# A decoder layer on one core: a new order of its stages on four engines, and another table of filler matmuls

## The chip, the cores and the metric

The program runs on one core of a Trainium2 chip. A core has a matrix engine (TensorE, PE in the profile, with PEld for its weight loads), a vector engine (DVE), a scalar engine for activation functions (ACT), a general one (POOL) and queues of DMA transfers, issued here by SyncE (SP). The engines run side by side, each through its own fixed list of instructions, and wait for one another at semaphores. The metric is the device time of one execution in microseconds; before the change it is 1631.66 us, the median of 3 runs (1631.18 to 1633.02).

## The reference

The input is x (4 sequences of 1024 tokens, 256 channels) and a context of 64 tokens for each sequence, all in float32. One decoder layer is computed from three parts:

```python
# 1. recurrent attention: layer norm, projections, a rotation scan, short causal convolutions,
#    then for each of 16 heads a state of 16 x 16 that is carried over the tokens:
Sd = gt[..., None, None] * Sst
kS = jnp.einsum('bhk,bhkv->bhv', kt, Sd)
Snew = Sd + jnp.einsum('bhk,bhv->bhkv', kt, bt[..., None] * (vt - kS))
ot = jnp.einsum('bhk,bhkv->bhv', qt, Snew)
# ... rms norm of ot, times silu(gate), output projection, residual
# 2. differential cross attention to the context: scores, softmax, two value sums subtracted, residual
# 3. depthwise convolution, pointwise silu, then all 8 experts weighted by a top-2 router,
#    rms norm, a small gelu feed-forward, sum
```

## The kernel before

The 1024 tokens are cut into 8 blocks of 128 tokens (x 4 sequences, so 512 columns). The state of part 1 is carried from block to block, and inside a block over 8 chunks of 16 tokens. The program is a software pipeline with ten turns, `i` from -1 to 8 (`turns`, L365 on). In turn `i` three blocks are worked on at once: the input projections of block `i+1`, the recurrent attention of block `i`, and parts 2 and 3 of block `i-1`. Turn -1 has only the first of these, turn 0 the first two, turn 7 the last two, turn 8 the last one. Turns 1 to 6 have all three and are called the steady turns here.

What order an engine works in is written out by hand in the table `ORDER`, one list of stages for each engine. A `+` before a stage means block `i+1`, a `-` block `i-1`, no sign block `i`. The numbers behind the name are its index. One list serves all turns, and a stage that a turn doesn't have is passed over. Nothing is scheduled by a planner.

The stages that matter here, on PE unless said otherwise:

- `sum.0` to `sum.3` open a turn: sums of squares for the l2 norms, of what ACT squared (`sq`).
- `turn1` transposes the input block into bank 7; `rot`, `unrot`, `cond`, `gate`, `db` and `proj.0` to `proj.7` are its projections. All of them use PSUM bank 7, so each waits until ACT or DVE has emptied the one before.
- `sc`, `pt`, `pv` are the cross attention in eight units `u`: scores, transposes of the probabilities (`pt.2u`, `pt.2u+1`), value sums. `pt` and `pv` share PSUM bank 6. ACT copies each `pt` out, DVE (`av`) takes each `pv` out. `pt.2u` waits for `av.(u-1)`.
- `z.c`, `d1.c`, `cs.c`, `co.c` are the recurrence of chunk `c`, many small matmuls on parts of the array, with DVE's `zc`, `m`, `s`, `o` between them and POOL's `dec`.
- `moe.0` to `moe.31` are the experts (512 columns each) with ACT's silu behind them, DVE's `acc` after that. They have slack and fill the recurrence.
- `mo`, `turn6`, `ffd`, `ffu` are the end of part 3; `onorm`, `wo` the end of part 1. After `wo.1` come DVE's `x1` and `spread`, ACT's `spread` and `sq.0`, and then `sum.0` of the next turn.
- `silu.0` to `silu.2` on ACT are silu of the convolved q, k, v, and in `silu.2` of the gate too. POOL's `bv` needs `silu.2`; the next turn's `sq` needs them.

`KEEP` is a second table: at the stages that it names, PE first runs so many filler matmuls of the identity with itself (128 x 128, L1440), whose result nobody reads. Its keys are the turn (1 stands for all steady turns), the sign, the stage and its index. In turns above 0 the fillers write bank 7, so `keep` (L1434) first waits until whoever last used bank 7 has been read; the variable `emptied`, set by every stage that writes bank 7, says which event that is. In the profile each filler is two records.

Of the kernel before, what the change touches and what calls it, by code (L numbers as in the profile page):

```python
# [105 lines left out]
def steps(words):  # L106

    out = []
    for word in words.split():
# [11 lines left out]
        -pt.13 +db -pv.6 +proj.0 -turn3.0 -pt.14 +proj.1 -pt.15 -wp.0 z.0 -pv.7 +proj.2 -turn4.0 z.1 cs.0.0 +proj.3
        -turn3.1 cs.0.1 z.2 -wp.1 +proj.4 z.3 d1.1 -pw.0 +proj.5 co.0.0 -turn4.1 co.0.1 cs.1.0 -router.0 cs.1.1 -moe.0
        z.4 d1.2 +proj.6 co.1.0 -moe.1 co.1.1 cs.2.0 -pw.1 cs.2.1 +proj.7 -moe.2 z.5 d1.3 -moe.3 co.2.0 -router.1
        co.2.1 cs.3.0 -moe.4 cs.3.1 -moe.5 z.6 d1.4 -moe.6 -moe.7 co.3.0 -moe.8 co.3.1 cs.4.0 -moe.9 cs.4.1 -moe.10
        -moe.11 -moe.12 -moe.13 -moe.14 -moe.15 -moe.16 -moe.17 z.7 d1.5 -moe.18 -moe.19 co.4.0 -turn5.0 co.4.1 cs.5.0
# [2 lines left out]
        co.7.1 -ffd.0 -turn6.1 -ffu.0 onorm.0 onorm.1 wo.0 -ffd.1 -ffu.1 wo.1'''),
    "dve": steps('''
        spread -ln2.0.0 +ln1.0 -ln2.0.1 +ln1.1 dsel -ln2.1.0 norm.0 -ln2.1.1 gsub norm.1 norm.2 norm.3 -max.0 -max.1  # L130
        am.0 -av.0 am.1 -max.2 -av.1 +turn1 am.2 +rot.0 -max.3 am.3 -av.2 +rot.1 solve.0 -max.4 -av.3 +unrot.0
        +unrot.1 -max.5 solve.1.0 solve.1.1 solve.2.0 solve.2.1 solve.3.0 -av.4 -anorm.0.0 solve.3.1 solve.4.0
        solve.4.1 solve.5.0 solve.5.1 -anorm.0.1 -max.6 -av.5 solve.6.0 solve.6.1 solve.7.0 +cond solve.7.1 solve.8.0
        -max.7 solve.8.1 solve.9.0 solve.9.1 +db solve.10.0 -av.6 solve.10.1 solve.11.0 solve.11.1 solve.12.0
        solve.12.1 solve.13.0 solve.13.1 solve.14.0 solve.14.1 solve.15 +beta -wp.0 -ln3.0.0 zc.0 -ln3.0.1 -av.7 m.0
        -anorm.1.0 zc.1 -anorm.1.1 -dconv.0 s.0 zc.2 +conv.0 -wp.1 -ln3.1.0 zc.3 m.1 -ln3.1.1 -x1T.0 o.0 s.1 zc.4 m.2
        -dconv.1 +conv.1 o.1 s.2 zc.5 -x1T.1 m.3 o.2 s.3 zc.6 m.4 -top.0 -top.1 -acc.0 -acc.1 -acc.2 -acc.3 -acc.4 o.3
        s.4 -acc.5 -acc.6 -acc.7 zc.7 m.5 +conv.2 o.4 s.5 -acc.8 -acc.9 -acc.10 -acc.11 -acc.12 -acc.13 -acc.14 m.6
        o.5 s.6 -acc.15 m.7 -hnorm.0 o.6 s.7 -hnorm.1 o.7 onorm.0 onorm.1 -ffu.0 -ffu.1 x1'''),
    "act": steps('''  # L140
        spread sq.0 sq.1 -ln2.0 sq.2 +ln1 rs.0 +turn1 rs.1 -ln2.1 -turn2.0 sq.3 -turn2.1 rs.2 -qx.0 rs.3 gexp kx.0
        kx.1 dexp -qx.1 -max.0 vturn -pt.0 -pt.1 kx.2 kx.3 -max.1 kx.4 kx.5 -pt.2 -pt.3 kx.6 kx.7 -max.2 -pt.4 -pt.5
        -max.3 -pt.6 -pt.7 +gate.0 -max.4 -pt.8 -pt.9 +gate.1 +cond.0 -max.5 -asq.0 -anorm.0 -pt.10 -pt.11 +cond.1
        -max.6 -pt.12 -pt.13 -max.7 mkq.0 +proj.0 -turn3.0 -pt.14 mkq.1 +proj.1 -pt.15 -ln3.0 +db mkq.2 -asq.1 +proj.2
        -anorm.1 -turn4.0 -turn3.1 +proj.3 mkq.3 +blog +proj.4 -ln3.1 -pw.0 -turn4.1 mkq.4 +proj.5 mkq.5 +silu.0
        +proj.6 -moe.0 mkq.6 -moe.1 -pw.1 -moe.2 -moe.3 -moe.4 -moe.5 -top -moe.6 -moe.7 -moe.8 +proj.7 -moe.9 -moe.10
        -moe.11 -moe.12 -moe.13 -moe.14 +silu.1 mkq.7 -moe.15 -moe.16 -moe.17 -moe.18 -moe.19 -turn5.0 +silu.2 -moe.20
        -moe.21 -moe.22 -moe.23 -moe.24 osq.0 -moe.25 -moe.26 -moe.27 -moe.28 -moe.29 -moe.30 -moe.31 -hnorm.0
        -turn5.1 -turn6.0 -hnorm.1 -ffd.0 -turn6.1 osq.1 onorm.0 onorm.1 -ffd.1'''),
# [1761 lines left out]
```

How the kernel before makes its waits and increments, by code:

```python
    def wait(self, step=None):  # L92
        step = self.count if step is None else step
        self.eng.wait_ge(self.sem, self.i * self.per + step if self.per else step)
# [290 lines left out]
        @block.sync  # L386
# [11 lines left out]
            load_weights(["cin"], ld_cin)
            load_scratch(ramp, "ramp", ld_ramp)
            sp.dma_start(bias_row, biases[:, :]).then_inc(ld_b, 16)
            load_weights(["dw", "ctrl"], ld_proj)
            for n, name in enumerate(("wk", "wv", "ctx")):
                load_scratch(stage[:, 512 * n:512 * n + 512], name, ld_ctx)
            load_scratch(stage[:, 2048:3072], "ctxd", ld_ctx)
            load_weights(["wo", "ffu"], ld_rest)
            sp.wait_ge(su["split"], 1)
            for n in range(3):
                sp.dma_start(bias3[n:n + 1, :].rearrange("o (p n) -> o p n", p=NBR), bias_part[n]).then_inc(ld_b3, 16)
# [7 lines left out]
            def store(n):  # L419
                sp.wait_ge(ev["done"].sem, ev["done"].at(n, 2))
                sp.dma_start(rows(out, n).rearrange("b p d -> p b d"), ot[:, :, :]).then_inc(x_out.sem, 16)
# [1 line left out]
            def load_residual(i):  # L424
                sp.wait_ge(ev["tinv"].sem, ev["tinv"].at(i))
                load(xres, xres_in, i)
# [1 line left out]
            def values(i):  # L429
                sp.wait_ge(ev["vt_sb"].sem, ev["vt_sb"].at(i, 2))
                if i:
                    sp.wait_ge(v_in.sem, v_in.at(i - 1, 64))
                    sp.wait_ge(ev["r"].sem, ev["r"].at(i - 1, 8))
# [26 lines left out]
                def fin(name, ins):  # L461
                    ins.then_inc(ev[name].sem, 1)
```

## Time and profile before

| what | value |
|---|---|
| median of the runs shown | 1631.66 us |
| the profiled execution's own time | 1631.66 us |
| its span from first to last instruction | 1629.9 us |
| PE busy | 1526.6 us (94% of the span) |
| DVE busy | 1220.2 us (75%) |
| ACT busy | 845.6 us (52%) |
| POOL busy | 204.8 us (13%) |
| chain that ended last, by engine | PE 77%, DVE 17%, ACT 3% |

The page has the busy share of each engine in 40 slices of the span; PE stands at 9 tenths or more in nearly all of them, and so does its granted clock, save in the first slices. A filler counts as busy. So PE's busy share says how full its list is, not how much of it is needed: what a turn really waits for has to be read from the timeline, where an idle time stands in brackets behind the instruction that it delayed, with what released it.

### The profile page before, as it was taken

The numbers are of one execution on the slowest core, as the hardware profiler recorded it, in microseconds if no ns is written. First come the engines' busy times: TensorE is split into PE (matmuls) and PEld (weight loads), VectorE is DVE, ScalarE is ACT, GpSimd is POOL, SyncE is SP. The second block draws the span as 40 slices with busy tenths as digits, with TensorE's granted clock in tenths as the row PEclk, the third lists the DMA queues.
The fourth block names the chain that finished last, engine by engine and source line by source line (L and its number), as shares of the span: only waits on it lengthen the run. The fifth ranks groups of instructions, "written<-read, shape, count | busy, mean of one in ns | idle before, by whom it ended". The sixth has DMA issues, their size and how long they took to land.

```text
span 1629.9 us, 39565 instructions
## 1 busy us (share of the span) xinstructions
PE 1526.6 (94%) x16532; PEld 1040.2 (64%) x16598; DVE 1220.2 (75%) x3201; ACT 845.6 (52%) x1612; POOL 204.8 (13%) x212
## 2 busy tenths in 40 slices
...
DMA packets 20217, 31.75 MB, mean 19 GB/s; under 512 B 1480, under 2 KB 17864, under 8 KB 19784
## 3 DMA queue, kind: packets, MB, share of 16 engines
...
## 4 chain that ended last, share of the span: by engine, by line
PE 77%; DVE 17%; ACT 3%; issue 3%; DVEq 0%
PE bank L1781 15%; PE bank L1518 7%; PE bank L1729 6%; PE bank L1397 6%; PE four L1590 4%; PE bank L1440 4%; PE bank L1719 4%; PE bank L1520 3%; PE bank L1422 3%; PE bank L1705 3%; PE four L1642 2%; PE four L1609 2%; PE four L1658 2%; PE bank L1429 2%; PE four L1422 2%
## 5 line engine op out<-in xcount | busy, mean ns | idle before, releaser
L1781 PE MATMUL bank<-w_sb,cs 128*128 128x512 f32 x512 | 257.8, 614 | 0.1
L791 ACT ACTIVATE cs<-bank 128x512 f32<-128x512 f32 x128 | 76.2, 595 | 203.5 <-remote 130.3
L510 POOL TENSOR_TENSOR decayed<-state,pk 128x512 f32<-128x512 f32 x64 | 69.7, 1090 | 716.4 <-DVE state L1165 716.4
L1440 PE MATMUL bank<-c_sb 128*128 128x128 f32 x1070 | 141.1, 286 | 5.3 <-DMA c_sb<-in_consts 5.3
L1440 PEld LDWEIGHTS bank<-c_sb 128*128 128x128 f32 x1070 | 134.4, 200 | 17.7 <-issue 10.9
L1729 PE MATMUL bank<-vx_sb,cs 128*128 128x136 f32 x1024 | 136.7, 286 | 8.1 <-ACT cs L745 8.1
L745 ACT COPY cs<-bank 128x512 f32<-128x512 f32 x128 | 74.9, 585 | 127.0 <-PE bank L1719 127.0
L1345 DVE SCALAR_TENSOR_TENSOR cs<-cs,rwt 128x256 f32<-128x256 f32 x224 | 117.9, 526 | 26.9 <-ACT cs L791 14.8
L1729 PEld LDWEIGHTS bank<-vx_sb,cs 128*128 128x128 f32 x1024 | 125.7, 192 | 17.0 <-ACT cs L745 11.6
L1781 PEld LDWEIGHTS bank<-w_sb,cs 128*128 128x128 f32 x512 | 89.5, 189 | 73.0 <-issue 64.1
L1518 PE MATMUL bank<-hT,w_sb 128*128 128x512 f32 x256 | 124.4, 608 | 9.1 <-ACT pre L595 6.2
L1719 PE MATMUL bank<-c_sb,cs 128*128 128x128 f32 x512 | 81.2, 281 | 22.4 <-ACT cs L745 14.7
L738 ACT ACTIVATE cs<-cs 128x1024 f32<-128x1024 f32 x64 | 67.4, 1052 | 63.8 <-DVE cs L1243 63.8
L1238 DVE TENSOR_REDUCE pkc<-bank 128x8 f32<-128x512 f32 x128 | 82.7, 682 | 21.1 <-PE bank L1705 20.9
L1037 DVE SCALAR_TENSOR_TENSOR qkv<-pre,l_sb,qkv 128x512 f32<-128x512 f32 x144 | 97.5, 746 | 0.0
L1243 DVE TENSOR_TENSOR cs<-bank,pkc 128x512 f32<-128x512 f32 x128 | 81.9, 681 | 20.7 <-PE bank L1719 20.7
L1165 DVE SCALAR_TENSOR_TENSOR state<-four,c_sb,decayed 128x128 f32<-128x128 f32 x256 | 71.9, 344 | 31.7 <-PE four L1642 29.4
L1719 PEld LDWEIGHTS bank<-c_sb,cs 128*128 128x128 f32 x512 | 55.6, 141 | 59.6 <-issue 48.7
L545 ACT ACT_TABLE_LOAD x66 | 84.7, 1283 | 1.2
L1705 PE MATMUL bank<-kbx,cs 32*128 32x256 f32 x512 | 83.6, 400 | 0.2 <-ACT cs L733 0.2
L1397 PE MATMUL bank<-cs,w_sb 128*128 128x256 f32 (+1 forms) x320 | 80.1, 389 | 0.4 <-DVE cs L1290 0.4
L1148 DVE SCALAR_TENSOR_TENSOR shared<-four,c_sb 128x256 f32<-128x256 f32 x128 | 55.5, 475 | 32.8 <-PE four L1609 32.5
...
## 6 DMA issues: line engine op xcount, KB each, us to landing
...
```

What stands on the lines that cost most here:

```text
L545: nc.scalar.preload_act_table_set(name)
L1037: ins = stt(dst, pre[:, n % 4, :, t:TB + t], L("conv", 4 * n + t, 4 * n + t + 1), dst, ALU.mult, ALU.add)
L1238: step.append(link(red(mx[:, a, :], sc[a], AX.X, ALU.max)))
L1243: fin("psub", tt(prob[:, 4 * a:4 * a + 4, :, :].rearrange("p h f n -> p f h n"), sc[a].rearrange("p (f h) n -> p f h n", f=2), mx[:, a, :] ...
L1345: ins = stt(comb[:, b, :], src, wgt, comb[:, b, :], ALU.mult, ALU.add)
L1397: last = mm(dst, lhs(k), rhs(k), start=k == 0, stop=k == n - 1)
L1440: mm(bank[7 if i > 0 else 6][:, 0:P], ident, ident, start=True, stop=True)
L1518: last = mm(dst, ctrl[:, k, cc:cc + P], hT[:, k, :], start=k == 0, stop=False)
L1705: last = mm(bank[4 + a][:, 256 * f:256 * f + 256], qx[r:r + 32, f, b * TB:b * TB + TB], kbx[r:r + 32, f, b, :], start=True, stop=True)
L1719: last = nc.tensor.transpose(bank[6][:, h * P:h * P + P], prob[:, 4 * n + h, :, :].rearrange("p f n -> p (f n)"), ident)
L1729: last = mm(bank[6][:, 34 * h:34 * h + 136], probT[:, h, :], vx_sb[:, at:at + 136], start=True, stop=True)
L1781: mm(dst, x1T[:, k, b * TB:b * TB + TB], ew[:, k, ep * 512:ep * 512 + 512], start=k == 0, stop=False)
```

## The change

Three things are changed. The lists in `ORDER` for PE, DVE, ACT and POOL are in another order (the same stages on each). `KEEP` has other places and counts: 535 fillers in all before, 281 now; in turns -1, 0, each steady turn, 7 and 8 there were 84, 117, 25, 74 and 110, and now there are 87, 78, 0, 36 and 80. And `keep` no longer asks who last used bank 7: it waits for the last projection of block `i`, which ran in the turn before; this will do only in turns that have no block `i+1`.

```diff
 ORDER = {
     "pe": steps('''
-        sum.0 sum.1 decay sum.2 +turn1.0 -turn2.0 +turn1.1 grow -turn2.1 -qx.0 sum.3 -sc.0.0 -qx.1 -sc.0.1 vturn raw.0
+        sum.0 sum.1 decay sum.2 +turn1.0 +turn1.1 -turn2.0 grow -turn2.1 -qx.0 sum.3 -sc.0.0 -qx.1 -sc.0.1 vturn raw.0
...
     "pool": steps('''
         spread kx.0 kx.1 kx.2 kx.3 scale.0 kx.4 scale.1 kx.5 kx.6 scale.2 kx.7 scale.3 scale.4 scale.5 scale.6 scale.7
-        dec.0 dec.1 dec.2 dec.3 dec.4 dec.5 +bv dec.6 -ffd.0 dec.7 -ffd.1'''),
+        dec.0 dec.1 dec.2 dec.3 dec.4 dec.5 dec.6 -ffd.0 dec.7 -ffd.1 +bv'''),
...
-            emptied = [None]
-
             def keep(i, count):
 
                 if count and i > 0:
-                    name, *at = emptied[0]
-                    pe.wait_ge(ev[name].sem, ev[name].at(*at))
+                    pe.wait_ge(ev["pre_sb"].sem, ev["pre_sb"].at(min(i, NI - 1), 8))
                 for _ in range(count):
                     mm(bank[7 if i > 0 else 6][:, 0:P], ident, ident, start=True, stop=True)
...
                     fin("turn1_ps", last)
-                    emptied[0] = ("turn1_v" if k else "turn1_a", i)
```

The same line goes from every other stage that writes bank 7. The line numbers of the changed kernel are 5 to 15 lower than those before.

In the middle of a steady turn PE's list stood so before (L1719 is `pt.12` and then `pt.13`, L1440 the fillers, L1530 to L1403 `db`, of which the first of four equal parts stands here, L1729 `pv.6`, L1518 and L1520 `proj.0`, L1429 `turn3.0`):

```order
L1705 MATMUL bank<-kbx,cs 128x256 x4
L1719 MATMUL bank<-c_sb,cs 128x128 x4
L1440 MATMUL bank<-c_sb 128x128 x2
L1719 MATMUL bank<-c_sb,cs 128x128 x4
L1530 MATMUL bank<-w_sb,hT 128x32 x2
L1531 MATMUL bank<-w_sb,rotb 128x32
L1403 MATMUL bank<-bias,ones 128x32
...
L1729 MATMUL bank<-vx_sb,cs 128x136 x8
L1518 MATMUL bank<-hT,w_sb 128x512 x2
L1520 MATMUL bank<-rotb,w_sb 128x512
L1429 MATMUL bank<-c_sb,cs 128x128 x4
```

And so it stands now (L1704 is `pt`, L1516 to L1398 `db`, L1505 and L1507 `proj.0`, L1714 `pv.6`, L1424 `turn3.0`):

```order
L1690 MATMUL bank<-kbx,cs 128x256 x4
L1704 MATMUL bank<-c_sb,cs 128x128 x4
L1516 MATMUL bank<-w_sb,hT 128x32 x2
L1517 MATMUL bank<-w_sb,rotb 128x32
L1398 MATMUL bank<-bias,ones 128x32
...
L1704 MATMUL bank<-c_sb,cs 128x128 x4
L1505 MATMUL bank<-hT,w_sb 128x512 x2
L1507 MATMUL bank<-rotb,w_sb 128x512
L1714 MATMUL bank<-vx_sb,cs 128x136 x8
L1424 MATMUL bank<-c_sb,cs 128x128 x4
```

`db` has moved between the two transposes, the two fillers are gone, and `proj.0` stands ahead of `pv.6`.

At the end of a steady turn PE's list was this (L1397 `ffd`, L1429 `turn6.1`, L1440 fillers, L1820 `ffu`, L1665 `onorm`, L1415 `wo.0`, L1422 `wo.1`, L1543 `sum.0` of the next turn):

```order
L1397 MATMUL bank<-cs,w_sb 64x256 x2
L1429 MATMUL bank<-c_sb,cs 128x128 x4
L1440 MATMUL bank<-c_sb 128x128 x4
L1820 MATMUL bank<-w_sb,cs 128x256 x2
L1665 MATMUL four<-spare,c_sb 128x512 x2
L1415 MATMUL four<-bias,ones 128x512 x2
L1397 MATMUL bank<-cs,w_sb 64x256 x2
L1440 MATMUL bank<-c_sb 128x128 x11
L1820 MATMUL bank<-w_sb,cs 128x256 x2
L1422 MATMUL four<-w_sb,kn 128x256 x8
L1440 MATMUL bank<-c_sb 128x128 x8
L1543 MATMUL four<-rota,c_sb 128x512
```

It is this now (L1392 `ffd`, L1424 `turn6.1`, L1650 `onorm`, L1410 `wo.0`, L1805 `ffu`, L1417 `wo.1`, L1528 `sum.0`):

```order
L1392 MATMUL bank<-cs,w_sb 64x256 x2
L1424 MATMUL bank<-c_sb,cs 128x128 x4
L1650 MATMUL four<-spare,c_sb 128x512 x2
L1410 MATMUL four<-bias,ones 128x512 x2
L1805 MATMUL bank<-w_sb,cs 128x256 x2
L1392 MATMUL bank<-cs,w_sb 64x256 x2
L1805 MATMUL bank<-w_sb,cs 128x256 x2
L1417 MATMUL four<-w_sb,kn 128x256 x8
L1528 MATMUL four<-rota,c_sb 128x512
```

All 23 fillers of this place are gone, and `ffu.0` has moved behind `wo.0`.

On ACT the same place was this before (L811 the gelu of `ffd.1`, L645 `spread`, L631 `sq.0`):

```order
L545 ACT_TABLE_LOAD
L811 ACTIVATE cs<-bank,l_sb 64x256
L545 ACT_TABLE_LOAD
L645 ACTIVATE lgc<-edb 128x64
L631 ACTIVATE rota<-qkv 128x512
```

And now (L806 the gelu, L613 and L615 `silu.2`, L640 `spread`, L626 `sq.0`):

```order
L540 ACT_TABLE_LOAD
L806 ACTIVATE cs<-bank,l_sb 64x256
L540 ACT_TABLE_LOAD
L613 ACTIVATE qkv<-qkv 128x512 x2
L615 ACTIVATE sgs<-sgs 128x1024
L540 ACT_TABLE_LOAD
L640 ACTIVATE lgc<-edb 128x64
L626 ACTIVATE rota<-qkv 128x512
```

`silu.2` has moved from the middle of the turn to its very end, with one load of a function table more.

## Rows read from the trace of the kernel before

**Rows 1.** Stretches, one for each turn: start:end, us, busy time of each engine, PEclk
```profile
0.00:90.30 90.30, 62.18 (x273) 39.15 (x273) 45.04 (x140) 29.78 (x44) 3.10 (x6) 0.91 0.27 103
90.30:225.20 134.90, 121.76 (x1716) 87.84 (x1716) 90.86 (x225) 56.37 (x114) 23.22 (x25) 0.94 0.07 17
225.20:408.20 183.00, 177.19 (x1980) 117.88 (x1989) 148.63 (x391) 104.26 (x201) 25.57 (x27) 1.00 0.06 16
408.20:592.80 184.60, 178.76 (x1979) 119.45 (x1988) 148.56 (x391) 104.20 (x201) 25.50 (x27) 0.99 0.06 16
...
1327.90:1490.50 162.60, 153.03 (x1952) 110.92 (x1960) 123.89 (x324) 84.03 (x166) 22.44 (x24) 1.00 0.06 15
1490.50:1629.90 139.40, 121.53 (x714) 91.54 (x715) 68.48 (x178) 49.88 (x90) 2.53 (x2) 0.99 0.01 5
```

**Rows 2.** The fillers in the page's groups: records, busy us, mean ns of one
```profile
L1440 PE MATMUL bank<-c_sb 128*128 128x128 f32 x1070 | 141.1, 286 | 5.3 <-DMA c_sb<-in_consts 5.3
```

**Rows 3.** Timeline, PE, end of a steady turn: start us, duration, line, records, idle before
```profile
950.88 2.72 PE L1440 MATMUL bank<-c_sb 128*128 128x128 f32 x22
953.43 1.03 PE L1820 MATMUL bank<-w_sb,cs 128*128 128x256 f32 x4
954.30 3.62 PE L1422 MATMUL four<-w_sb,kn 128*128 128x256 f32 x16
957.75 1.95 PE L1440 MATMUL bank<-c_sb 128*128 128x128 f32 x16
960.21 1.13 PE L1543 MATMUL four<-rota,c_sb 128*128 128x512 f32 x2 [0.51 <-ACT rota L631]
```

**Rows 4.** Timeline, ACT, the same turn: silu.2, then the turn's end
```profile
921.51 1.29 ACT L618 ACTIVATE qkv<-qkv 128x512 f32<-128x512 f32 x2 [1.48 <-DVE qkv L1037]
922.71 1.04 ACT L620 ACTIVATE sgs<-sgs 128x1024 f32<-128x1024 f32 x1
...
951.31 1.28 ACT L545 ACT_TABLE_LOAD   x1
952.61 0.47 ACT L811 ACTIVATE cs<-bank,l_sb 64x256 f32<-64x256 f32 x1
...
959.38 0.26 ACT L645 ACTIVATE lgc<-edb 128x64 f32<-128x64 f32 x1 [5.00 <-DVE edb L1069]
```

**Rows 5.** Timeline, PE, cross attention in a steady turn
```profile
839.77 0.63 PE L1719 MATMUL bank<-c_sb,cs 128*128 128x128 f32 x4 [0.21 <-DVE cs L1256]
...
841.16 0.63 PE L1719 MATMUL bank<-c_sb,cs 128*128 128x128 f32 x4 [0.32 <-ACT cs L745]
...
844.34 2.10 PE L1729 MATMUL bank<-vx_sb,cs 128*128 128x136 f32 x16
...
849.29 0.60 PE L1719 MATMUL bank<-c_sb,cs 128*128 128x128 f32 x4
```

**Rows 6.** Timeline, DVE: the last instruction of av.6
```profile
847.50 0.29 DVE L1256 TENSOR_TENSOR cs<-cs 128x128 f32<-128x128 f32 x1
```

**Rows 7.** Timeline, PE: two experts before small tiles, and two before more experts
```profile
901.51 1.98 PE L1781 MATMUL bank<-w_sb,cs 128*128 128x512 f32 x4
903.64 0.46 PE L1658 MATMUL four<-shared,rq 32*64 32x64 f32 x16
...
929.32 1.88 PE L1781 MATMUL bank<-w_sb,cs 128*128 128x512 f32 x4
...
931.25 1.88 PE L1781 MATMUL bank<-w_sb,cs 128*128 128x512 f32 x4
```

**Rows 8.** Stretches ahead of and under a lower clock, columns as in rows 1
```profile
199.80:203.40 3.60, 1.41 (x56) 1.06 (x50) 3.39 (x8) 0.00 (x0) 0.84 (x1) 1.00 0.02 5
476.50:479.90 3.40, 3.40 (x18) 3.40 (x18) 1.85 (x6) 2.65 (x5) 0.00 (x0) 0.50 0.02 5
```

**Rows 9.** Timeline, PE, first turns: rot.1 at the half clock, fillers at the half clock
```profile
29.66 3.52 PE L1397 MATMUL bank<-hT,w_sb 128*128 128x512 f32 x4 [4.28 <-DVE rota L992]
...
184.26 5.49 PE L1440 MATMUL bank<-c_sb 128*128 128x128 f32 x24
```

More of the change, by code:

```diff
@@ L121 @@
[L121 to L125, printed above, removed]
@@ L140 @@
-    "act": steps('''
[L141 to L149, printed above, removed]
+        -sc.3.1 raw.6 -pt.4 +rot.0 -pt.5 raw.7 -pv.2 +rot.1 -sc.4.0 -sc.4.1 -pt.6 +gate.0 -pt.7 d1.0 -pv.3 -sc.5.0
@@ new lines @@
+        -sc.5.1 +unrot -pt.8 -pt.9 +gate.1 -pv.4 -sc.6.0 -sc.6.1 -pt.10 +cond -pt.11 -pv.5 -sc.7.0 -sc.7.1 -pt.12 +db
+        -pt.13 +proj.0 -pv.6 -turn3.0 -pt.14 +proj.1 -pt.15 -wp.0 -pv.7 z.0 +proj.2 -turn4.0 z.1 cs.0.0 +proj.3
+        -turn3.1 cs.0.1 z.2 -wp.1 +proj.4 -pw.0 z.3 d1.1 +proj.5 co.0.0 co.0.1 cs.1.0 -turn4.1 cs.1.1 -router.0 -moe.0
+        z.4 d1.2 +proj.6 co.1.0 co.1.1 cs.2.0 -moe.1 cs.2.1 -pw.1 -moe.2 -moe.3 +proj.7 z.5 d1.3 -router.1 co.2.0
+        co.2.1 cs.3.0 -moe.4 cs.3.1 -moe.5 -moe.6 -moe.7 z.6 d1.4 -moe.8 -moe.9 co.3.0 -moe.10 -moe.11 -moe.12 co.3.1
```

73 lines of the change are left out of this document (36 added, 37 removed).

## The prediction

> **What bounds the kernel now.** I read the turns first [rows 1]: turns -1 and 0 take 90.3 and 134.9 us, turn 7 162.6, turn 8 139.4, and a steady turn 183.0 or 184.6; with six of these from 225.2 to 1327.9, 1102.7 us or two thirds of the span hang on what one steady turn does. PE is busy 177.2 of the 183.0 us there, DVE 148.6, ACT 104.3. So the work on PE's list bounds a steady turn, and only two things can shorten it: fillers that stand on the path, and gaps.
>
> Then the fillers. The page counts 1070 records, 141.1 us [rows 2], which looks like a large gain when 254 of the 535 go. What one costs is its pace: 8 fillers stand between 957.75 and their end, 22 records between 950.88 and 953.43, so 2.55 / 11 = 0.23 us each [rows 3]. 254 x 0.23 is 58 us, and that is the gain only if none of them stood where PE would have waited anyway.
>
> Last the timeline at the places where the fillers stand. At the turn's end 8 fillers run from 957.75 and PE still idles 0.51 us for ACT's `sq` [rows 3]; ACT's `spread` before it had idled 5.00 us for DVE [rows 4], which waited for `wo.1`. That is a chain of `wo.1`, DVE, ACT, `sum.0`, 2.46 us long (957.75 to 960.21), filled or not.
>
> **Part by part, a steady turn.** (1) The 8 fillers before `sum.0`: worth 0, since the chain behind them stays; 2.46 us of idle take their place.
>
> (2) The 11 before `ffu.1`: the gelu it waits for runs from 952.61 and ends at 953.08 [rows 4], `ffu.1` starts at 953.43 [rows 3], so the fillers overshoot by 0.3. The chain to that gelu (`osq.1`, table load, both `onorm`, table load) is unchanged. The 4 before `ffu.0` make room for `onorm`, which then waits for the same ACT chain. Gain -0.3.
>
> (3) `silu.2` at the end of ACT's list. It costs 1.14 + 1.04 us (921.51 to some 923.7) and a load of 1.28 on either side, the row-to-row time of a load being 1.30 [rows 4]: 953.08 + 1.30 + 2.2 + 1.30 = 957.9, and `spread` is not needed before 959.38. Hidden, 1.5 us to spare. POOL's `bv` (2.4 us) then ends near 957.9 too, before the turn ends. Cost 0. Here the Trainium skill speaks against the change: "ScalarE: Activation LUTs", section What ACT_TABLE_LOAD costs, puts some 1.38 us of drain on top of each 1.28 us load. By that, an estimate, the chain would end at 953.08 + 2.66 + 2.2 + 2.66 = 960.6, 1.2 us late in every turn. The trace disagrees: the gelu starts 1.30 after its load did [rows 4].
>
> (4) `db` between `pt.12` and `pt.13`. PE passes from 839.77 to 841.16 [rows 5], 1.39 us for a transpose, two fillers (2 x 0.23) and 0.32 of idle, so that the transpose itself is some 0.6 of it, and the fillers and the idle are 0.8; `db`, which stands there now, covers both: -0.8. Its input `cond` has moved up on DVE to just behind `av.5`, which is just in time (some 0.1 us of wait). But `proj.0` now stands ahead of `pv.6`. `pv.6` started at 844.34, and `av.6` ended at 847.79 [rows 6]; `pt.14`, which waits for `av.6`, came at 849.29 [rows 5], 1.5 us later, with `proj.0` and `turn3.0` between. Now only `turn3.0` (0.44) stands between `pv.6` and `pt.14`. I walked the engines through: `pt.12` at +0.5 (DVE has `solve` steps put ahead of `max.5`), `db`, `pt.13`, `proj.0`, `pv.6` at 846.8, `av.6` ends 1.4 us behind its end of 848.8, so `pt.14` starts at 850.3 and has waited 1.1 us. That is 1.0 later than before, with the -0.8 already in it. Bounds: if DVE keeps its old pace, `pt.14` is only 0.2 late; if a `max` slips too, 1.8 late. I take +1.0, as the walk stands on measured durations.
>
> (5) `turn1.1` before `turn2.0`: it must wait for ACT's copy, which `turn2.0` used to cover, +0.3 after 0.17 us of an older wait is absorbed.
>
> (6) Fewer changes between full-array and small-tile matmuls. I count 28 blocks of small-tile stages from `z.0` to `co.7.1` before and 25 now, as `co.c.1` now follows `co.c.0` directly for c = 0 to 2. One such change costs PE 0.2: two experts with their bias take 2.13 us before small tiles (901.51 to 903.64) and 1.93 before another expert [rows 7], and coming back costs 0.1 or less. 3 x 0.25 = -0.75; bounds -0.3 (a half stage waits for the one before) and -1.0. The Trainium skill has the same in words ("TensorEngine Tiling (Array Packing)", Key Properties: changing the mode drains the engine), and the rows bear it out.
>
> (7) The recurrence, later on: between `d1.c` and `cs.c` and between `cs.c.1` and the next `d1` there is at least one expert or projection, 1 to 3 us, against DVE's 0.5 and 1.1. DVE now does eight `acc` in a row before `o.3` and `s.4`, but `z.7` comes late enough. 0, bounds 0 and +1.
>
> Sum: -0.3 (2) + 1.0 (4) + 0.3 (5) - 0.75 (6) + 0.1 (`cs.0.0` waits for `m.0` behind `anorm`) = +0.35. Some 0.3 of (5) is lost again in the wait of `pt.14` and must not count twice, so about +0.1. Six turns: +0.6, bounds -7 and +9.
>
> **The clock.** The fillers also keep PE's granted clock up. In the steady turns it fell to half (1.2 GHz) three times, for 3.4 us each; one was at 476.5 [rows 8], while PE never stood idle. Such a turn is 184.6 against 183.0 [rows 1]: a fall costs 1.6. In turn 0 it fell at 203.4 after a stretch in which PE was busy 1.41 of 3.60 us [rows 8], with one idle time of 2.1 us. The change makes two idle times of some 2.4 us at each steady turn's end, where there was none over 0.5. One or the other may now bring a fall. Bounds: none more (0) and two in each turn (12 x 1.6 = +19). The nearest row is the fall at 203.4, after a like idle time but with less work around it. I take one more fall in every second turn: 3 x 1.6 = +4.8.
>
> **The other turns.** Turn -1: 13 fillers ran before `turn1.0` and were lost; `rot.1` then ran at half clock, 3.5 us [rows 9] where 1.8 would do. 26 now stand after `turn1.1` and warm it in time, and end before DVE is ready for `rot.1`: -1.7. But 45 instead of 37 fillers stand before turn 0, 10.0 us where the chain needs 9.6: +0.4; and those between `gate` and `cond` are gone, so half-clock matmuls may return there: +0.5. Sum -0.8. Turn 0: 12 fillers at half clock took 5.4 us (184.26 to 189.68) [rows 9] on the path to the chunk behind them. Now 3 stand there, but DVE's setup work is put before `s.4`, so that only a part of it comes back: I find `m.5` 1.2 us earlier; and 16 instead of 21 fillers before `wo.1` gain 0.6. -2.0 with the rest, bounds -5 and +2. Turn 7: 10 fillers before `turn2.0` delay by +0.6; fewer in the attention (14 instead of 46) gain 2.4, since only those that overshoot were on the path: -1.8, bounds -5 and +1. Turn 8: 11 us of fillers stand in waits of `pt` and `pv`, and go from `pv.3` on; the waits stay. Some 1.5 gained in the middle, 2.5 lost by half-clock stretches among transposes with nothing between: +1.0, bounds -3 and +6.
>
> Total: +0.6 + 4.8 - 0.8 - 2.0 - 1.8 + 1.0 = +1.8 on the span of 1629.9, so 1631.7. Around the span lie 1631.66 - 1629.9 = 1.8 us; the profiled execution took 1631.66, the same as the median. Forecast 1633.5, by itself 1628 to 1639.
>
> **Rivals.** (A) The clock falls at both waits of each steady turn's end. For: the fall at 203.4 after 2.1 us. Against: wide matmuls stand on either side here. The sum without its clock term is 1628.7; with 12 falls more it is 1648. Slower from the fourth on. Chance 0.10. (B) `pt.14` and what follows waits longer than I walked, or the recurrence waits for `s.4`: 1.5 us more in each of six turns, 1642.5. For: DVE is 81% busy there and many of its stages have moved. Against: experts have slack. 0.15. (C) No further fall, and `pt.14` doesn't wait: then `db`'s cover counts in full, 1.1 less per steady turn, so 1633.5 - 4.8 - 6.6 - 0.6 = 1621.5. For: the idle times are next to 512-column matmuls, and the end of `pv.6` is modelled. Against: `pv.6` and `pt.14` are next to each other. 0.25. (D) A switch of ACT's function table costs as much again as its load, and the end of ACT's list becomes the bound: 1.2 us x 7 = 8.4, so 1642. Against: loads are followed after 1.30 us [rows 4]. 0.05. This is the page's rule from (3). That the change does nothing is no rival: 254 fillers surely go.
>
> **Numbers.** Forecast 0.45, A 0.10, B 0.15, C 0.25, D 0.05. The range leaves out most of A and the fast edge of C: 1619 to 1646. What a measurement here can tell from no change is 0.2%, or 3.3 us. Faster than 1628.4: C nearly whole (0.23) and a sixth of the forecast (0.08), 0.31. Slower than 1634.9: A, B and D nearly whole (0.28) and three tenths of the forecast (0.13), 0.41. Within: 0.28.
>
> **What would show it.** `sum.0` waits 2.4 us for ACT in each steady turn and `ffu.1` about as long, at the same turn length; `spread` on ACT still ends its idle by DVE, not by the table load (D if by the load); `pt.14` shows a wait for DVE's L1251 to L1256 group near 1 us (C if none); PEclk of steady turns 0.98 to 1.00, and stretches at 0.50 behind the turn's end (A if in all). PE's busy time should fall by about 58 us while the span stays. I am wrong if steady turns are below 181 or above 187 us.

## The result, and the profile after

The changed kernel takes 1670.69 us in the median (1668.26 to 1680.73), 38 us more than the kernel before, which took 1632.21 us in the same comparison; the ratio is 1.0248, with a 95% interval of 1.0205 to 1.029. The forecast was 1633.5, in a range of 1619 to 1646. It missed, and by far.

The profiled execution has a span of 1669.7 us, 39.8 more than before. These are its turns, the answer to [rows 1], with the same columns:

```profile
0.00:89.14 89.14, 59.13 (x278) 38.41 (x279) 45.04 (x140) 30.19 (x44) 3.49 (x7) 1.00 0.27 105
89.14:223.38 134.24, 114.74 (x1625) 77.70 (x1623) 89.93 (x225) 58.76 (x116) 22.78 (x24) 0.91 0.07 17
223.38:412.56 189.18, 177.92 (x1931) 116.19 (x1938) 148.04 (x391) 105.81 (x202) 25.75 (x27) 0.97 0.05 15
412.56:600.02 187.46, 176.31 (x1932) 115.31 (x1939) 148.01 (x391) 105.95 (x202) 25.76 (x27) 0.98 0.06 16
600.02:785.83 185.81, 174.66 (x1931) 113.97 (x1939) 148.02 (x391) 105.94 (x202) 25.75 (x27) 0.99 0.06 16
785.83:973.28 187.45, 176.30 (x1931) 115.44 (x1938) 148.01 (x391) 105.95 (x202) 25.75 (x27) 0.98 0.06 16
973.28:1163.85 190.57, 179.42 (x1932) 117.13 (x1939) 148.03 (x391) 105.94 (x202) 25.75 (x27) 0.96 0.06 15
1163.85:1351.33 187.48, 177.44 (x1942) 116.28 (x1949) 148.02 (x391) 105.92 (x202) 25.75 (x27) 0.98 0.05 13
1351.33:1516.94 165.61, 149.86 (x1890) 107.28 (x1897) 123.63 (x326) 84.33 (x166) 22.51 (x25) 0.98 0.06 14
1516.94:1669.70 152.76, 129.74 (x654) 95.74 (x655) 68.56 (x178) 50.13 (x90) 2.54 (x2) 0.87 0.01 4
```

The turn lengths go in steps of 1.6: 184.2 is missing, but 185.8, 187.5, 189.2 (189.0 by the steps) and 190.6 are that plus one, two, three and four. Each step is one stretch of 3.4 us at the half clock. Counted over both traces, a longer stretch as several of 3.4 us, they are:

| turns | before, us | stretches | after, us | stretches |
|---|---|---|---|---|
| -1 and 0 | 225.2 | 10 | 223.4 | 7 |
| 1 to 6 | 1102.7 | 3 | 1128.0 | 14 |
| 7 | 162.6 | 0 | 165.6 | 2 |
| 8 | 139.4 | 1 | 152.8 | some 11 |

So the steady turns lose 25.3 us: 11 more stretches at 1.6 are 17.6, and six times 1.2 (184.2 against the 183.0 of a turn without any) are 7.2. Turn 8 loses 13.4, with 39 us at the half clock instead of 3.4; turn 7 loses 3.0, its two stretches.

Where do they lie? One in each steady turn and two in some begin 66 to 69 us into the turn, in or just behind `db` (nine in all), three at 180 to 183 us behind the wait of `ffu.1`, one right at the start of turn 1, one at 108 us. Three of them follow another one directly. These rows (columns as in [rows 1]) are one such pair in turn 4, and then the end of turn 2, ahead of the lower clock and in it:

```profile
852.20:859.20 7.00, 7.00 (x26) 5.08 (x26) 4.20 (x10) 1.60 (x2) 0.00 (x0) 0.51 0.00 1
590.00:592.70 2.70, 1.24 (x6) 1.11 (x7) 2.38 (x7) 2.67 (x3) 0.00 (x0) 1.00 0.00 0
592.80:596.30 3.50, 3.50 (x11) 2.72 (x10) 0.59 (x1) 3.30 (x4) 2.35 (x1) 0.51 0.43 150
```

PE's timeline after shows the waits that the change made. The last two rows answer to [rows 5], the others to [rows 3] (start, duration, line, operands, records, idle before and its releaser):

```profile
585.87 1.10 PE L1650 MATMUL four<-spare,c_sb 128*128 128x512 f32 x2 [0.65 <-ACT spare L690]
...
591.46 1.13 PE L1805 MATMUL bank<-w_sb,cs 128*128 128x256 f32 x4 [2.19 <-ACT cs L806]
592.42 5.30 PE L1417 MATMUL four<-w_sb,kn 128*128 128x256 f32 x16
600.02 1.13 PE L1528 MATMUL four<-rota,c_sb 128*128 128x512 f32 x2 [2.29 <-ACT rota L626]
...
674.51 0.60 PE L1424 MATMUL bank<-c_sb,cs 128*128 128x128 f32 x4
676.17 0.63 PE L1704 MATMUL bank<-c_sb,cs 128*128 128x128 f32 x4 [1.05 <-DVE cs L1251]
```

`pt.14` waits 1.05 us for `av.6`, `ffu.1` 2.19 for the gelu, `sum.0` 2.29 for `sq`. `wo.1` behind the second of them takes 5.30 us where it took 3.62 [rows 3]: it is the work that runs at the half clock. ACT's list at the same place, against [rows 4]:

```profile
591.42 1.28 ACT L540 ACT_TABLE_LOAD   x1
592.72 1.15 ACT L613 ACTIVATE qkv<-qkv 128x512 f32<-128x512 f32 x2
593.77 1.04 ACT L615 ACTIVATE sgs<-sgs 128x1024 f32<-128x1024 f32 x1
594.82 1.28 ACT L540 ACT_TABLE_LOAD   x1
599.19 0.26 ACT L640 ACTIVATE lgc<-edb 128x64 f32<-128x64 f32 x1 [3.09 <-DVE edb L1064]
```

`silu.2` stands between its two loads, starts 1.30 us behind the first, and 3.09 us of idle are left behind the second. Its move is hidden.

### The profile page after: what moved, and what is told of

Read it like the earlier page. It is cut to its first block, busy times and chain, and to the rows that moved or that the text cites. A ratio compares the mean times of both kernels' runs of the same rounds, so it can differ in the third digit from the quotient of the medians.

```text
span 1669.7 us, 38572 instructions
## 1 busy us (share of the span) xinstructions
PE 1515.5 (91%) x16038; PEld 1013.4 (61%) x16090; DVE 1215.3 (73%) x3201; ACT 858.9 (51%) x1620; POOL 205.8 (12%) x212
## 4 chain that ended last, share of the span: by engine, by line
PE 74%; DVE 17%; ACT 6%; issue 3%; DVEq 0%; ACTq 0%
PE bank L1766 11%; PE bank L1505 8%; PE bank L1714 7%; PE bank L1392 5%; PE four L1575 4%; PE bank L1704 4%; PE bank L1690 4%; PE bank L1507 3%; PE bank L1417 3%; DVE cs L1340 3%; PE four L1594 2%; PE four L1643 2%; PE bank L1432 2%; PE four L1417 2%; PE four L1627 2%
## 5 line engine op out<-in xcount | busy, mean ns | idle before, releaser
L1714 PE MATMUL bank<-vx_sb,cs 128*128 128x136 f32 x1024 | 141.3, 293 | 10.1 <-ACT cs L740 10.1
L1714 PEld LDWEIGHTS bank<-vx_sb,cs 128*128 128x128 f32 x1024 | 132.7, 199 | 22.3 <-ACT cs L740 14.6
L1505 PE MATMUL bank<-hT,w_sb 128*128 128x512 f32 x256 | 134.2, 649 | 9.9 <-ACT pre L590 6.8
L1340 DVE SCALAR_TENSOR_TENSOR cs<-cs,rwt 128x256 f32<-128x256 f32 x224 | 113.1, 505 | 24.7 <-ACT cs L786 13.0
L1704 PE MATMUL bank<-c_sb,cs 128*128 128x128 f32 x512 | 86.4, 294 | 30.7 <-ACT cs L740 16.1
L1704 PEld LDWEIGHTS bank<-c_sb,cs 128*128 128x128 f32 x512 | 59.1, 148 | 70.9 <-issue 62.4
L1690 PE MATMUL bank<-kbx,cs 32*128 32x256 f32 x512 | 89.2, 408 | 2.1 <-DVE cs L1238 1.4
L1505 PEld LDWEIGHTS bank<-hT,w_sb 128*128 128x128 f32 x256 | 47.8, 204 | 57.0 <-issue 37.7
L1160 DVE SCALAR_TENSOR_TENSOR state<-four,c_sb,decayed 128x128 f32<-128x128 f32 x256 | 71.7, 342 | 14.3 <-PE four L1627 13.4
L1392 PE MATMUL bank<-cs,w_sb 128*128 128x256 f32 (+1 forms) x320 | 80.1, 389 | 0.2 <-issue 0.2
L1432 PEld LDWEIGHTS bank<-c_sb 128*128 128x128 f32 x562 | 75.5, 213 | 5.2 <-issue 4.3
```

The costliest lines, as they stand in the source:

```text
L1340: ins = stt(comb[:, b, :], src, wgt, comb[:, b, :], ALU.mult, ALU.add)
L1392: last = mm(dst, lhs(k), rhs(k), start=k == 0, stop=k == n - 1)
L1432: mm(bank[7 if i > 0 else 6][:, 0:P], ident, ident, start=True, stop=True)
L1505: last = mm(dst, ctrl[:, k, cc:cc + P], hT[:, k, :], start=k == 0, stop=False)
L1690: last = mm(bank[4 + a][:, 256 * f:256 * f + 256], qx[r:r + 32, f, b * TB:b * TB + TB], kbx[r:r + 32, f, b, :], start=True, stop=True)
L1704: last = nc.tensor.transpose(bank[6][:, h * P:h * P + P], prob[:, 4 * n + h, :, :].rearrange("p f n -> p (f n)"), ident)
```

## The experiments

All run with the old wait on bank 7 (`emptied`), which a filler in a steady turn needs. "A clean turn" is a steady turn in which the clock doesn't fall. Within one kernel the clean turns agree within 0.1 us, save that turn 6 is up to 0.25 us longer. Where a kernel has none, its length is worked out from the others at 1.6 us a stretch. Lengths and stretches come from the one profiled execution of each kernel, medians from all its runs.

**Order and table apart.** Four kernels: the new `ORDER` with the old `KEEP`; the old order without the steady fillers; the old order with the new table; the new order and table with the turn's end filled again.

```diff
 # order_only: ORDER of after, KEEP of before, save
-(1, -1, "pt", 13): 2
+(1, 1, "db"): 2
 # before_no_steady: ORDER and KEEP of before, without
-(1, -1, "ffu", 0): 4, (1, -1, "ffu", 1): 11, (1, -1, "pt", 13): 2, (1, 0, "sum", 0): 8
 # before_new_keep: ORDER of before, KEEP of after
 # after_fill_end: ORDER and KEEP of after, and
+(1, 0, "sum", 0): 8, (1, -1, "ffu", 1): 11
```

> The new order with the old table of fillers (535; the two of each steady turn that stood before pt.13 stand before db here, which now comes right behind pt.12), and with the old wait on bank 7. Theory T1, the fillers: the loss of the change (38.5 us) is mostly the clock, 14 stretches of 3.4 us at the half clock in steady turns instead of 3 and 11 in turn 8 instead of 1, and all of these come from fillers that are gone. Then this kernel has few falls, and only the idle time that the order itself makes remains, some 1.3 us a steady turn: 1632 + 8 = 1640 us, between 1632 and 1645. Theory T2, the order: db's new place and the moved stages bring the falls at db themselves; then falls remain at db in all six steady turns (about 9 x 1.6 = 14 us) and the kernel takes 1650 to 1658 us.

Measured: 1657.63 us (1655.55 to 1658.61), ratio 1.0148. The time is the one that T2 named, but not by its mechanism: no stretch at `db` in any turn, two in the steady turns in all (both at 105 us). A clean turn takes 185.6. Its loss is 2.6 us of order and misplaced fillers in each steady turn, 6.1 in turn 7 (three stretches) and 3.1 in turn -1 (24 us at the half clock instead of 17; it took 94.2 with the same table in the old order too). Four fillers that stood in a wait ahead of `ffu.0` are on the path now that it comes behind `wo.0`, 0.9 us of the 2.6.

> The kernel before without its 25 fillers in each steady turn (8 before sum.0, 4 and 11 before ffu.0 and ffu.1, 2 before pt.13); those of turns -1, 0, 7 and 8 stay. T1: falls appear at db in every steady turn and at the turn's end in about half of them, as in the changed kernel: 11 more x 1.6 = 17.6 us, less 1 to 2 us for fillers that stood on the path: 1647 us, 1643 to 1652. T2: the fillers alone change little, at most two or three falls more: 1632 to 1638 us. My prediction's arithmetic (fillers at a turn's end worth nothing, -0.3 at ffu.1) gives 1630.

Measured: 1657.04 us (1655.85 to 1658.42), ratio 1.015. More than T1 had: every steady turn has three stretches, two at 67 us and one at 180, and takes 187.8, that is 183.0 + 3 x 1.6. One steady turn, and the stretch behind `db` in it:

```profile
600.90:788.60 187.70, 178.11 (x1939) 116.46 (x1939) 148.82 (x390) 104.23 (x201) 25.48 (x27) 0.97 0.06 16
668.00:674.80 6.80, 6.80 (x34) 6.80 (x35) 3.12 (x8) 2.65 (x5) 0.00 (x0) 0.51 0.00 0
```

This is 25 us lost with nothing reordered. PE is as busy as before (178.1 against 177.2 us) although it runs 25 fillers less: the stretches took what the fillers had.

> The kernel before with the whole new table of fillers (281), in the old order. T1: the steady turns lose as in the kernel before without steady fillers, 15 us, and turns 7 and 8 some 13 to 16 more by falls in turn 8 (its fillers in the cross attention went from 33 to 16): 1660 us, 1655 to 1668. T2: 1635 to 1645, since falls need the new order too.

Measured: 1675.07 us (1673.17 to 1675.17), ratio 1.0254: slower than the changed kernel, and above T1's range. The steady turns are those of before_no_steady (187.8, the first 189.5); turn 0 (137.4), turn 7 (168.0) and turn 8 (150.5) add 19. So the new table alone costs more than the whole change. In the steady turns the new order has 14 stretches with this table, the old order 19, so what the table costs depends on the order too.

> The changed kernel (new order, new table) with 19 fillers put back in each steady turn: 11 before ffu.1 and 8 before sum.0, with the old wait on bank 7. T1: the falls at the turn's end (224, 405, 593 and 1156 us, four of the 14) go, those at db (nine to ten) stay: 1670.7 - 4 x 1.6 = 1664 us, 1660 to 1668. T2 says the same of the turn's end; the run tells how many falls hang on these 19 fillers, and if those at db go too (fillers at a turn's end working 65 us later), it is 1650 or less.

Measured: 1663.56 us (1656.39 to 1670.88), ratio 1.0173. As T1 says: the stretches at 180 us are gone, those at `db` stay (eleven in six turns). Its runs spread from 1656.39 to 1670.88, and the profiled one is the slowest, so eleven is rather the upper end.

**Which fillers.**

```diff
 # before_minus_two: KEEP of before, without
-(1, -1, "pt", 13): 2
 # before_only_two: of the steady fillers of before only
 (1, -1, "pt", 13): 2
 # after_two: KEEP of after, and
+(1, 1, "db"): 2
 # after_refilled: KEEP of after for turns -1, 0 and 7, of before for turn 8, and
+(1, 1, "db"): 2, (1, 0, "sum", 0): 8, (1, -1, "ffu", 1): 11
```

> The kernel before without the two fillers ahead of pt.13 in each steady turn; the other 23 stay. Without all 25 a steady turn took 187.8 us, three stretches of 3.4 us at the half clock more (two at 67 us of the turn, where db runs, one at 179 to 180, ahead of sum.0). Theory P, each fall hangs on the fillers just ahead of it: the two at 67 us come back, 183.0 + 3.2 = 186.2 us a turn, in all 1631.5 + 6 x 3.2 less the odd falls it had = 1648 us, 1645 to 1651. Rival S, falls hang on the sum of fillers in a turn: 23 of 25 are there, and nothing changes, 1630 to 1634 us.

Measured: 1652.93 us (1647.94 to 1654.42), ratio 1.0114. It is above P's range, but P's place holds: one to three stretches at `db` in each of five turns, nine in all (the sixth turn had one at 103 us). S is out. What the two fillers had covered is seen in PE's timeline there:

```profile
480.40 0.63 PE L1704 MATMUL bank<-c_sb,cs 128*128 128x128 f32 x4 [0.21 <-DVE cs L1241]
481.80 1.00 PE L1704 MATMUL bank<-c_sb,cs 128*128 128x128 f32 x4 [0.77 <-ACT cs L730]
482.59 0.90 PE L1515 MATMUL bank<-w_sb,hT 128*128 128x32 f32 x4
```

`pt.13` comes 1.40 us behind `pt.12`, as in [rows 5] (1.39): they stood in its wait and cost nothing. Without them the wait is 0.77 instead of 0.32, and the transpose and `db` run at half speed (0.90 for the four records that take 0.53 at the full clock).

> The kernel before with only the two fillers ahead of pt.13 in each steady turn; the 23 at the turn's end are out. P: the fall at 180 us stays and those at 67 us are gone, 184.6 us a turn: 1640 us, 1637 to 1643. S: 2 of 25 are nearly none, 1653 to 1658 us as without all of them.

Measured: 1639.2 us (1637.37 to 1642.31), ratio 1.0039. P: exactly one stretch in each steady turn, at 176 us, during `ffu.1` and `wo.1`, and none at `db`. Its six turns are all like this one:

```profile
409.34:593.79 184.45, 175.32 (x1943) 113.77 (x1943) 148.69 (x391) 104.23 (x201) 25.54 (x27) 0.99 0.06 16
```

So a clean one takes 182.8: the fillers at the turn's end stood on the path with 0.2 us.

> The changed kernel with two fillers ahead of db in each steady turn, nothing else put back. P: the nine or ten falls at db go, those at the turn's end stay: 1670.7 - 9.5 x 1.6 + 6 x 0.46 = 1658 us, 1654 to 1662. S: no change, 1666 to 1675 us.

Measured: 1660.35 us (1653.34 to 1670.02), ratio 1.0166. None of the nine stretches at `db` is left. But in four of the six turns there is now one at 105 us, where the changed kernel had one in six turns, and one at 180. P holds for the place, not for the sum: what goes at one place can come back at another. A clean turn takes 184.5.

> The changed kernel with 21 fillers in each steady turn (2 ahead of db, 11 ahead of ffu.1, 8 ahead of sum.0) and turn 8's table of before (110 instead of 80). Turns -1, 0 and 7 as changed, 89 + 134 + 166 = 389 us; if the order alone costs 1.2 and the fillers 0.5 to 1.5 us a steady turn, 6 x 185.0 = 1110; turn 8 141.4 as in the new order with the old table. With 1.8 around the span 1642 us, 1638 to 1648. If the falls of turn 8 come from the new order and not from its table, 1652 us or more.

Measured: 1642.57 us (1635.55 to 1646.62), ratio 1.0051. As expected. Turn 8 takes 141.4 us with the table of before, in the new order, so its falls come from its table. A clean turn takes 184.7. It runs 156 fillers more than the changed kernel, and takes 28 us less.

**What is left in the order.** To find the 1.7 us between clean turns (184.7 and 183.0) I set the two timelines of PE side by side from each turn's start. They are level at 46.3 us; at `pt.8` the new order is 0.6 late, at `pt.14` 1.4. This is `order_only`, `sc.5` ahead of `unrot`, and the kernel before, `unrot` ahead of `sc.5`:

```profile
650.05 1.69 PE L1690 MATMUL bank<-kbx,cs 32*128 32x256 f32 x8
651.67 1.13 PE L1472 MATMUL bank<-qkv,c_sb 128*128 128x512 f32 x2
```

```profile
641.06 1.02 PE L1487 MATMUL bank<-qkv,c_sb 128*128 128x512 f32 x2
642.01 1.14 PE L1705 MATMUL bank<-kbx,cs 32*128 32x256 f32 x8
```

`sc.5` starts at once but takes 1.62 us instead of 1.07: before, `unrot` seems to have stood in a wait of `sc.5`'s second part, one that the profile doesn't list as idle. Putting it back tests that.

```diff
 # refilled_unrot_back: after_refilled, and in PE's list
-d1.0 -pv.3 -sc.5.0 -sc.5.1 +unrot -pt.8
+d1.0 -pv.3 +unrot -sc.5.0 -sc.5.1 -pt.8
 # refilled_db_back: after_refilled, the two fillers ahead of pt.13 again, and
--pt.12 +db -pt.13 +proj.0 -pv.6
+-pt.12 -pt.13 +db -pv.6 +proj.0
 # before_new_edges: KEEP of before, turns -1 and 8 of after
 # before_new_first: KEEP of before, turn -1 of after
```

> The refilled new order (21 steady fillers, 184.7 us for a steady turn in which the clock doesn't fall) with unrot back ahead of sc.5 on PE. In the trace sc.5 takes 1.62 us from row to row in the new order and 1.07 in the old, and from there on the new order is 0.6 late. Theory G (the order's loss is made of single places): 184.1 us a turn. Rival H (the lateness is ACT's or DVE's new order and only shows there): 184.7, the 0.6 reappears at pt.8 or gate.1. The median moves by falls more than by this (1636 to 1646); the verdict is the length of a turn without falls.

Measured: 184.1 us in all six turns, none with a fall (1640.72 us, ratio 1.0045). G.

> The refilled new order with db behind pt.13 and pv.6 ahead of proj.0 on PE, as before; the two fillers stand ahead of pt.13 again. In the new order pt.14 waits 1.06 us for DVE's av.6 and is 0.8 us later than pt.12 accounts for. G: that wait goes, 183.9 us a turn without falls. H: the wait stays or moves to another pt, 184.7. 1633 to 1643 us.

Measured: 184.1 us (1638.95 us, ratio 1.0044). The wait of `pt.14` is gone. G, with 0.2 less gained than I had expected.

> The kernel before with the new table in turns -1 and 8 alone; turns 0 to 7 keep the old one. Theory K, turn 8 loses by its own table of fillers (80 for 110) in any order: turn 8 takes 150 to 153 us instead of 139.4, with 33 to 39 us at the half clock, in all 1643 us. Rival L, the new order is part of it: 145 or less, 1636. Turn -1 with its new table takes 89.2 instead of 90.3 us.

Measured: 1643.82 us (1640.2 to 1648.32), ratio 1.0073. K: turn 8 takes 152.4 us in the old order, as in the new.

```profile
1490.05:1642.40 152.35, 129.25 (x654) 96.08 (x655) 68.53 (x178) 50.13 (x90) 2.54 (x2) 0.88 0.01 4
```

The two timelines of turn 8 show why. Cross attention with its fillers, before:

```profile
1546.94 0.63 PE L1719 MATMUL bank<-c_sb,cs 128*128 128x128 f32 x4 [0.42 <-DVE cs L1256]
1548.34 0.63 PE L1719 MATMUL bank<-c_sb,cs 128*128 128x128 f32 x4 [0.77 <-ACT cs L745]
1548.80 1.06 PE L1440 MATMUL bank<-c_sb 128*128 128x128 f32 x8
1549.70 2.07 PE L1729 MATMUL bank<-vx_sb,cs 128*128 128x136 f32 x16
```

And in the changed kernel, without them:

```profile
1581.71 1.09 PE L1704 MATMUL bank<-c_sb,cs 128*128 128x128 f32 x4 [0.77 <-ACT cs L740]
1583.47 3.99 PE L1714 MATMUL bank<-vx_sb,cs 128*128 128x136 f32 x16 [0.68 <-ACT cs L740]
```

Four fillers stood in a wait of 0.7 us, and `pv` behind them took 2.07 us; without them it takes 3.99. That is the price of the half clock. It isn't shown that this one empty wait brought it: the clock had fallen 11 us earlier in the changed kernel, and the `pt` ahead of the wait takes 1.09 us instead of 0.63. This is the whole stretch, with PE busy for 15.08 of its 17.20 us:

```profile
1572.40:1589.60 17.20, 15.08 (x64) 12.85 (x65) 7.38 (x17) 4.46 (x6) 0.00 (x0) 0.50 0.00 0
```

> The kernel before with the new table in turn -1 alone. In the profiles with the old table turn -1 took 90.3, 90.2, 93.4 and 94.2 us, with 17 to 24 us at the half clock; with the new one 89.1, 89.2, 89.2, 89.2 and 90.6, with none or one stretch. If turn 0 behind it is not longer (it took 137.4 instead of 135.0 when both had the new table), this is the one part of the change that gains: 1630.5 us, 1628 to 1632, ratio 0.999. If turn 0 gives it back, 1632.

Measured: 1631.68 us, ratio 0.9995 (0.9977 to 1.0013). No gain: turn -1 took 90.4 us here, and turn 0 136.4.

**The last three**, run to see whether anything is left, and whether fillers can beat the kernel before.

```diff
 # refilled_both_back: both edits of PE's list together
 # before_three: KEEP of before, and
-(1, -1, "pt", 13): 2
+(1, -1, "pt", 13): 3
 # before_three_ten: before_three, and
-(1, -1, "ffu", 1): 11
+(1, -1, "ffu", 1): 10
```

> The refilled new order with both places of PE's list put back, unrot ahead of sc.5 and db behind pt.13 with pv.6 ahead of proj.0. Each alone brought a steady turn without falls from 184.7 to 184.1 us. If they are separate (G), 183.5; what is then left over 183.0 is the onorm wait of 0.65 us at the turn's end. If one covers the other, 184.1. Median 1632 to 1641, by falls in turns 1 to 7.

Measured: 183.5 us for a clean turn: the two places add up. 1635.4 us (1632.94 to 1641.71), ratio 1.0015 (0.9996 to 1.0034). With fillers and two places of one list put back, no loss is left that the interval can tell from none; a clean turn is still 0.5 us longer than before. PE is level with the kernel before at `pt.15` (76.7 us into the turn, both) and 0.55 late at `ffd.0` (167.29 against 166.74), so this rest arises in the recurrence.

> The kernel before with three fillers ahead of pt.13 in steady turns instead of two. PE waits 0.32 us for ACT there, so the third (0.23) stands in a wait and costs nothing. If the number of fillers ahead of db sets how often the clock falls there, the falls at 68 us of a turn (one in six turns in the profile of before, two or three in two kernels with the same steady turns) are gone, 1.6 us each: 1629 us, 1627 to 1631.5, and 183.0 us for every turn without a fall at 103. If the falls that are left don't depend on it, 1631.5.

Measured: 1635.2 us (1626.99 to 1638.71), ratio 1.0009 (0.9994 to 1.0023), above what was expected. The profiled execution, the fastest of 13, had no stretch in its six turns of 183.0; the median shows nothing of it.

> As before with three fillers ahead of pt.13, and ten instead of eleven ahead of ffu.1. The eleven overshoot the gelu by 0.3 us, so the tenth's place is worth 0.23 a turn: 182.8 us a steady turn, 1628 us, 1625 to 1631, if no fall comes at 180; with one fall at 180 in each turn 184.4 and 1637.

Measured: 1634.22 us, ratio 1.0 (0.9982 to 1.0018). A clean turn takes 182.8, the 0.2 of the tenth filler; but three turns had a stretch at 68 us all the same. Over the profiles of the twelve kernels with two or three fillers at `db`, 14 stretches fell there in 72 turns; of the five without, 53 in 30 turns. So two fillers prevent most of them. What is left comes in some turns and not in others, and a third filler doesn't visibly change that. No version that beats the kernel before came out of this.

## Why the prediction missed, step by step

**What bounds the kernel: held.** PE's list bounds a steady turn, and the fillers' 58 us were not there to be gained. But one sentence at its end was wrong: PE's busy time fell by 11 us (1526.6 to 1515.5), not by 58, since matmuls at the half clock are busy for longer.

**The clock: the step that failed.** I put it at +4.8, three falls more. It was 11 more in the steady turns (17.6 us), two in turn 7 and some ten in turn 8; with turns 7 and 8 whole (3.0 and 13.4) that is 34 of the 39.8 us. The 17.6 lie inside the bound of +19 that I gave, but by luck: that bound was two falls at each turn's end, and there were four there in all. Three choices in it were wrong. I looked for danger where the change makes long waits, at the turn's end, and it was there (rival A, chance 0.10, comes nearest with its mechanism): without those fillers one stretch comes in each turn (before_only_two), in the changed kernel in half of them. But two of three stretches come from taking out the two fillers ahead of `pt.13`, which I had entered as 0.46 us of cover and nothing else, although the only row of a fall in a steady turn that I showed [rows 8] lay right behind them. And in the other turns I gave the clock next to nothing, 2.5 us in turn 8 and no term at all in turn 7: turn 8 got +1.0 in all, bounds -3 and +6, and cost 13.4. "Fillers in a wait are worth 0" was read as worth 0 in both directions. They cost nothing there, but what they hold up is the speed of what stands behind.

**Turn's end (1), (2), (3): held.** `sum.0` waits 2.29 us (2.4 told), `ffu.1` 2.19, the ends of the turns stay where they were but for 0.2 (0.3 told), and `silu.2` is hidden. Rival D is out: ACT's `silu.2` starts 1.30 us behind the start of its load. The drain that "ScalarE: Activation LUTs" in the Trainium skill adds (What ACT_TABLE_LOAD costs) would have put it 1.4 us later. The trace doesn't show it, on either side of a load: the next load starts at 594.82, 0.01 us after `silu.2` ends.

**`db` and `pt.14` (4): held.** `pt.12` comes at +0.6 (0.5 told), `pt.14` waits 1.05 us for `av.6` (1.1 told) and is some 0.9 late (1.0 told, once the two fillers that order_only has there are taken off its 1.4). What I had not seen is why `pt.12` is late: I put it to DVE, and it is `unrot` behind `sc.5`.

**`turn1.1` (5): missed by its size.** +0.3 was told. The wait of 0.68 us is there, but an older one of 0.24 and one of 0.17 go, and both orders are level 8.8 us into the turn: 0.

**Fewer changes of tile size (6): the term of the sum that failed.** The count was right, 28 blocks before and 25 after in the two clean turns, and so was the price of one change. But -0.75 didn't come; the term measured +0.5, the rest that is left in `refilled_both_back`. Summed from row to row, the work in small tiles takes about 20.1 us instead of 19.0 there, 1.04 more, and all the rest of PE's list gives back only half of that. Where `co.c.0`, `co.c.1` and `cs` follow one another the block takes 1.11 us (the second rows below, of `after_refilled`, 511.23 to 512.33 with the next wide matmul), and apart, in the kernel before, they take 0.39 and 0.52:

```profile
693.14 0.46 PE L1658 MATMUL four<-shared,rq 32*64 32x64 f32 x16
693.53 0.66 PE L1429 MATMUL bank<-c_sb,cs 128*128 128x128 f32 x4
694.12 0.34 PE L1658 MATMUL four<-shared,rq 32*64 32x64 f32 x8
...
694.64 0.61 PE L1765 MATMUL bank<-w_sb,cs 128*128 128x8 f32 x4
```

```profile
511.23 0.93 PE L1643 MATMUL four<-shared,rq 32*64 32x64 f32 x25
...
512.33 0.66 PE L1414 MATMUL bank<-c_sb,cs 128*128 128x128 f32 x4
```

In the kernel before `co.0.0` is over in 0.39, and the 0.2 that is saved by joining it is lost again inside the joined block, three times in a turn. The other 0.4 comes from late stages that stand in another order, as `cs.5.1` and `co.5.0`, 0.78 us instead of 0.52. The change of mode that "TensorEngine Tiling (Array Packing)" in the Trainium skill names (Key Properties: it drains the engine) is not contradicted: two experts still take 2.13 us before small tiles and 1.93 otherwise [rows 7]. What I left out is what else stands in the block. With (2) at -0.2, (4) at +0.9, (5) at 0 and (6) at +0.5, a clean turn comes to 184.2 where +0.1 gave 183.1.

**The other turns.** Turn -1 went by -1.1 (-0.8 told), turn 0 by -0.7 (-2.0 told; 24 us at the half clock instead of 17). Turn 7 without falls takes 162.4 in after_refilled: -0.2 where -1.8 was told.

**What stays open.** Why a stretch comes in one turn and not in the next, which runs the same work; why the stretches that leave `db` in after_two return at 105 us; and which fillers of turn 8 count, as its table, with 30 fewer and most in other places, was only tried whole. Turn 7's two stretches are gone in after_refilled but not in after_two, both with the new table of turn 7; no run isolates them. The third part of the change, the shorter wait in `keep`, was never tried by itself. Turns 7 and 8 have order and table of the changed kernel in after_fill_end and after_two, with the old wait: together they take 319.7 and 315.1 us, against 318.3, so no effect of it is seen beside the stretches. Which of DVE's, ACT's and POOL's moves gain or lose anything was not tried one by one.
